# A decoder kernel on one core: second self-attention turned one pair later, latent value products of two steps joined

## The chip, the cores and the metric

One core of a Trainium2 chip runs the whole program. The metric is the device time of one execution in microseconds (us), lower being better. TensorE is PE in the profile (PEld its weight loads), VectorE is DVE, ScalarE is ACT, GpSimd is POOL, SyncE is SP and issues all transfers.

## What is computed

The reference is a decoder of two layers on x of shape (4, 256, 256) with a context of shape (4, 256, 64). Each sublayer adds its result on the layer norm of x to x. The change touches two sublayers of the second layer:

```python
# self-attention, 16 heads of 16
scores = jnp.einsum('bthd,bshd->bhts', q, k) * softmax_scale
attn = jax.nn.softmax(scores, axis=-1)
ctx = jnp.einsum('bhts,bshd->bthd', attn, v)
return ctx.reshape(b, s, d) @ out_w.T + out_b
# latent attention, 16 heads, keys and values are the rotated context of 64 columns
scores = jnp.einsum('bhsr,bhlr->bhsl', q_r, k_r)
attn = jax.nn.softmax(scores, axis=-1)
ctx_c = jnp.einsum('bhsl,bld->bhsd', attn, kv_r)
```

Ahead of them stand the first layer (gated chunked attention, cross-attention, a mixture), behind them a feed-forward layer with experts.

## The kernel before, in words

The five engines each run one hand-written order of instructions and meet at semaphores. The second layer's two attentions go over TensorE like this.

**Self-attention.** The work is cut into 32 pairs of heads, K = 0 to 31, eight to a batch b (k = K mod 8). For each K, TensorE's loop (the one with `ALL + 3`) issues, in this order: the scores of pair K (`pair_scores`, L2256, tiles of 32 rows); the turn of pair K - 2 (`pair_turn`, L2269, eight transposes, full array); a quarter of the projections of the next batch in k = 0 to 3 (`project`, L2127 for queries, keys and values, L2133 for turning the values); the output projection of the batch before at k = 4 (`project_out`, L2294); the turn of its layer norm at k = 7 (`ln_turn`, L1844); and at even K the value products of four heads (`quad_values`, L2284, tiles of 32 columns). Softmax runs beside this: DVE takes row maxima (L1189) and reciprocals (L1193), ACT the exponentials and their sums (L1690), POOL the scaling (`normalise`, L742), and after the turn ACT and DVE each empty one bank of turned probabilities (L1685, L1198). The turn of a pair waits for POOL's scaling of it and for the emptying of the bank that the pair before filled. At k = 3 DVE also copies the turned values (`value_rows`, L1180) ahead of its bank copy. At k = 4 DVE adds the output projection to x (`attend_self`, L1210) and takes statistics (L847 to L854), POOL raises the variance to a power (`ln_power`, L667), and at k = 5 DVE finishes the norm (`ln_apply`, L862 to L868), behind that step's maxima and copy. ACT's evictions of the projections are `next_columns` (L1657, L1662, L1666).

**Latent attention.** 16 chunks n of two steps each, s = 0 to 31. TensorE's loop issues for each s: the scores (`step_scores`, L2359, full array); the value products of step s - 2 (`step_values`, L2381, tiles of 64 columns, two side by side); the first half of the turn of step s - 1 (`step_turn`, L2370); a tile of the query product of a later chunk (`latent_tile`, L2311), the second half of the turn; and then at even s the keys' product (`latent_query`, L2346), at odd s another tile. POOL scales (`scaled`, L780) and adds rotated parts (`rotated`, L772 and L773); ACT empties the turned banks (`turned`, L1741) and the value products (`attended`, L1747).

In the code quoted below only these functions matter.

Of the kernel before, what the change touches and what calls it, by code (L numbers as in the profile page):

```python
# [12 lines left out]
P = 128  # L13
# [20 lines left out]
ALL = PAIRS * B  # L34
OUT_AT = 4
LN_AT = 7
# [7 lines left out]
TILES = 2 * Q2 // P  # L44
A_AT = 24

WEIGHTS = "GGGGGGGGAAAAAAAAAAAAAAAAMMMM"
# [30 lines left out]
def last_use(p):  # L78

    return max(n for n in range(CHUNKS) if chunk(n)[0] == p)  # L80


# [120 lines left out]
def decoder(nc, a, out):  # L203
    with ExitStack() as kept:
# [36 lines left out]
        with ExitStack() as at_end:  # L241
            UE_hi = passing(at_end, "UE_hi", [P, KT, E6, 2, I6], F32R)
            passing(at_end, "l_places", [P, 3584])
            shared_lo = passing(at_end, "shared_lo", [P, SF, D], F32R)
        work = sb("work", [P, 9216])
# [8 lines left out]
        with ExitStack() as last:  # L254
# [38 lines left out]
        lat2 = work[:, 3 * T:4 * T].rearrange("p (t c) -> p t c", t=NT)  # L293
        lat = sb("lat", [P, NT, XC])
        latT = sb("latT", [P, T])

# [47 lines left out]
        a_q = work[:, 0:1024].rearrange("p (j m t) -> p j m t", j=2, m=KT)  # L344
        a_k = [work[:, at:at + 1024].rearrange("p (o m t) -> p o m t", o=2, m=KT) for at in (1024, 7744)]
        a_vT = work[:, 2048:2560].rearrange("p (m t) -> p m t", m=KT)
# [3 lines left out]
                 .rearrange("p o (g c) -> p o g c", g=4)[:, :, :, 0:D1] for n in range(TB * KT)] for at in (2560, 3616)]  # L350
        a_p = work[:, 4672:7744].rearrange("p (n t s) -> p n t s", n=6, t=TB)
        a_cT = HN[:, TB:2 * TB, :]
        a_pT = big[:, 8192:12288].rearrange("p (n l t) -> p n l t", n=8, l=TB)
        a_nm = sb("a_nm", [P, 6, TB])
        a_sum = sb("a_sum", [P, 6, TB])
        a_rc = sb("a_rc", [P, 6, TB])
        AS = [b[:, :].rearrange("p (t s) -> p t s", t=TB) for b in (bank[2], bank[3], bank[0], bank[6])]
# [301 lines left out]
        def _(pool):  # L659
# [78 lines left out]
            def normalise(K):  # L738

                pool.wait_ge(as_rc, K + 1)  # L740
                for n in (2 * K, 2 * K + 1):
                    nc.gpsimd.tensor_tensor(a_p[:, n % 6], a_p[:, n % 6],  # L742
                                            a_rc[:, n % 6, :].unsqueeze(2).broadcast_to([P, TB, S]), ALU.mult).then_inc(ap_ok, 1)

# [93 lines left out]
        def _(v):  # L838
# [344 lines left out]
            def attend_rows(K):  # L1183

                b, k = divmod(K, PAIRS)
                for n in (2 * K, 2 * K + 1):
                    if K < ALL:
                        v.wait_ge(as_mm, n + 1)
                        nc.vector.tensor_reduce(a_nm[:, n % 6, :], AS[n % 4], AX_X, ALU.max, negate=True).then_inc(as_nm, 1)  # L1189
                    if 1 <= K <= ALL and n == 2 * K:  # L1190
                        two = slice((2 * K - 2) % 6, (2 * K - 2) % 6 + 2)
# [21 lines left out]
            value_rows(0)  # L1213
            for K in range(ALL + 2):
                if K == PAIRS:
                    v.wait_ge(x_bias, 2)
                attend_rows(K)
# [216 lines left out]
        def _(act):  # L1434
# [245 lines left out]
            def attend_exps(K):  # L1680

                b, k = divmod(K, PAIRS)
                if 2 <= K <= ALL + 1:
                    act.wait_ge(at_mm, 2 * (K - 2) + 1)
                    nc.scalar.copy(a_pT[:, 2 * ((K - 2) % 4)], AT[0]).then_inc(at_ev, 1)  # L1685
                for n in (2 * K, 2 * K + 1):
                    if K < ALL:
                        act.wait_ge(as_nm, n + 1)
                        for t in range(TB):
                            ins = nc.scalar.activation(a_p[:, n % 6, t, :], AS[n % 4][:, t, :], ACT.Exp,  # L1690
                                                       bias=a_nm[:, n % 6, t:t + 1], accum_out=a_sum[:, n % 6, t:t + 1])
# [23 lines left out]

            for K in range(ALL + 2):
                attend_exps(K)
# [20 lines left out]
            def turned(s, j):  # L1738

                act.wait_ge(lt_mm, 2 * s + j + 1)  # L1740
                nc.scalar.copy(l_pT[:, j], LT[j]).then_inc(lt_ok, 1)  # L1741

            def attended(s):

                p, b = step(s)
                act.wait_ge(lv_mm, s + 1)
                nc.scalar.copy(l_cT[:, p, b * S:b * S + S], LC[:, s % 2, :]).then_inc(lc_ok, 1)  # L1747
# [14 lines left out]
            for s in range(STEPS + 2):  # L1762
# [71 lines left out]
        def _(pe):  # L1834
# [426 lines left out]
            def pair_turn(K):  # L2261

                for i, n in enumerate((2 * K, 2 * K + 1)):
                    pe.wait_ge(ap_ok, n + 1)
                    if K:
                        pe.wait_ge((at_ev, at_od)[i], K)
                    for l in range(TB):
                        for t in range(TB):
                            ins = nc.tensor.transpose(AT[i][:, l, t * P:t * P + P], a_p[:, n % 6, t, l * P:l * P + P], ident[:, :])  # L2269
                    ins.then_inc(at_mm, 1)  # L2270
# [92 lines left out]
            def step_turn(s, j):  # L2363
# [7 lines left out]
                ins.then_inc(lt_mm, 1)  # L2371

            def step_values(s):

                b = step(s)[1]
                pe.wait_ge(lt_ok, 2 * s + 2)
                if s >= 2:
                    pe.wait_ge(lc_ok, s - 1)
                for l in range(TB):
                    for j in range(2):  # L2380
                        ins = mm(LC[XC * j:XC * j + XC, s % 2, :], lat[:, TB * b + l, :], l_pT[:, j, l, :],  # L2381
                                 start=(l == 0), stop=(l == TB - 1))
                ins.then_inc(lv_mm, 1)

            def latent_out(t):

                pe.wait_ge(lc_ok, (27, 28, 31, 32)[t // TB])
                if t >= 2:
# [43 lines left out]
            for s in range(STEPS + 2):  # L2432
                if s < STEPS:
                    step_scores(s)
                if s >= 2:
                    step_values(s - 2)
# [91 lines left out]
```

## Time and profile before

| what | value |
|---|---|
| median of 3 runs | 934.17 us (933.75 to 935.42) |
| the profiled execution | 932.5 us, span of the trace 930.5 us |
| self-attention, first scores to last output projection | 444.4 to 567.4 us |
| latent attention's loop | 584.8 to 797.4 us |
| mean granted clock of TensorE | 0.993 of full speed |

In the rows, L and a number is the line of the kernel; the instruction's output and inputs stand as out<-in; x is a count; in brackets stands how long the engine had been idle and what released it.

### The profile page before, as it was taken

Reading aid. Unit: us, or ns where it says so; the run is one execution under the profiler, and the core shown is the slowest. Engines: PE = TensorE matmul, PEld = TensorE weight load, DVE = VectorE, ACT = ScalarE, POOL = GpSimd, SP = SyncE. Lnnn points to the kernel's source line nnn. Section 1 sums busy time; section 2 is a strip of 40 time slices with the busy share of each in tenths; the row PEclk is TensorE's granted clock in tenths of the full one; section 3 lists DMA queues with packets and bytes.
Section 4 is the critical chain, followed back from the end, with each engine's and each line's share of the span. In section 5 each row is a group of like instructions: output and inputs, shape, how many; then the busy total and the mean of one; then the engine's idle time right before and its main releaser. Section 6 shows DMA issues by size and latency. Waiting matters only on the chain.

```text
span 930.5 us, 16788 instructions
## 1 busy us (share of the span) xinstructions
PE 885.0 (95%) x5636; PEld 743.0 (80%) x5636; DVE 609.8 (66%) x1621; ACT 480.9 (52%) x1582; POOL 357.0 (38%) x304
## 2 busy tenths in 40 slices
PE   5999999999999999998999987899999999989998
PEld 4899999999999888786666655577777767789997
DVE  6577776777765375532556776766676753488887
ACT  3655655656562022334787782466666664443332
POOL 2243343333330010003456685667776663720000
PEclk9999999999999999999999999999999999989999
DMA  4011010110224103300000000000100110000000
GB/s 133 32 32 63 31 63 31 42 51 31 74 95 143 68 1 135 160 35 1 1 1 2 1 2 1 0 2 1 61 31 1 46 46 1 1 1 13 12 11 11
DMA packets 12277, 34.11 MB, mean 37 GB/s; under 512 B 2680, under 2 KB 7800, under 8 KB 11200
## 3 DMA queue, kind: packets, MB, share of 16 engines
q1 hardware_dynamic: 12224, 33.42, 10.2%
q8 instruction: 32, 0.52, 0.2%
q14 instruction: 21, 0.17, 0.1%
HBM read 32.36 MB, written 1.05 MB: 36 GB/s over the span
## 4 chain that ended last, share of the span: by engine, by line
PE 81%; DVE 8%; ACT 4%; POOL 3%; issue 3%; DMA 0%; SPq 0%; DVEq 0%; POOLq 0%; ACTq 0%
PE bank L1890 14%; PE bank L2407 7%; PE bank L2311 7%; PE bank L2000 5%; PE bank L2346 5%; PE bank L1902 4%; PE bank L2487 3%; PE bank L1938 3%; PE bank L2370 3%; PE bank L2381 3%; PE bank L2391 3%; PE bank L2359 3%; PE bank L1926 3%; PE bank L1913 3%; POOL work L742 2%
## 5 line engine op out<-in xcount | busy, mean ns | idle before, releaser
L690 POOL TENSOR_TENSOR norm<-norm,half 128x8 f32<-128x8 f32 x32 | 52.6, 1643 | 142.4 <-DVE norm L903 142.4
L1890 PE MATMUL bank<-W_hi,H_hi 128*128 128x384 f32 x256 | 94.2, 368 | 0.7 <-DVE H_lo L887 0.7
L780 POOL TENSOR_TENSOR work<-work,l_rc 128x512 f32<-128x512 f32 x64 | 65.3, 1042 | 63.5 <-DVE l_rc L1260 63.5
L1890 PE MATMUL bank<-W_hi,H_lo 128*128 128x384 f32 x256 | 86.9, 339 | 0.0
L1890 PE MATMUL bank<-W_lo,H_hi 128*128 128x384 f32 x256 | 86.8, 339 | 0.0
L1734 ACT ACTIVATE work<-bank,l_nm 128x256 f32<-128x256 f32 x128 | 58.9, 472 | 48.6 <-DVE l_nm L1254 48.2
L742 POOL TENSOR_TENSOR work<-work,a_rc 128x512 f32<-128x512 f32 x64 | 65.3, 1041 | 47.0 <-DVE a_rc L1193 46.7
L1254 DVE TENSOR_REDUCE l_nm<-bank 128x2 f32<-128x512 f32 x64 | 41.2, 686 | 46.7 <-PE bank L2359 46.7
L1487 ACT COPY work<-bank 128x512 f32<-128x512 f32 x64 | 37.5, 587 | 55.2 <-PE bank L1913 55.2
L667 POOL TENSOR_TENSOR ln_r<-ln_var,half 128x2 f32<-128x2 f32 x24 | 16.8, 698 | 125.1 <-DVE ln_var L854 125.1
L1690 ACT ACTIVATE work<-bank,a_nm 128x256 f32<-128x256 f32 x128 | 60.0, 502 | 6.9 <-DVE a_nm L1189 6.6
L1189 DVE TENSOR_REDUCE a_nm<-bank 128x2 f32<-128x512 f32 x64 | 43.1, 676 | 29.6 <-PE bank L2256 29.3
L1480 ACT ACTIVATE sq_out<-work 128x128 f32<-128x128 f32 x128 | 38.6, 303 | 39.9 <-DVE work L952 38.7
L2000 PE MATMUL bank<-o_w,big 128*128 128x256 f32 x256 | 58.7, 382 | 0.2 <-DVE X L1114 0.2
L2000 PEld LDWEIGHTS bank<-o_w,big 128*128 128x128 f32 x256 | 47.3, 190 | 8.1 <-issue 1.8
L1890 PEld LDWEIGHTS bank<-W_hi,H_hi 128*128 128x128 f32 x256 | 49.1, 192 | 3.3 <-issue 2.7
L1890 PEld LDWEIGHTS bank<-W_lo,H_hi 128*128 128x128 f32 x256 | 49.2, 192 | 0.7
L1890 PEld LDWEIGHTS bank<-W_hi,H_lo 128*128 128x128 f32 x256 | 48.8, 190 | 0.0
L1224 DVE TENSOR_TENSOR work<-bank,big 128x1024 f32<-128x1024 f32 x32 | 38.9, 1220 | 12.2 <-POOL work L773 8.4
L2311 PE MATMUL bank<-x_hi,A_hi 128*128 128x512 f32 x96 | 42.6, 444 | 4.5 <-DVE work L1224 2.3
L1805 ACT CAST act_hi<-work 128x256 fp32r<-128x256 f32 x48 | 19.5, 406 | 51.3 <-DVE work L1367 51.2
L673 POOL TENSOR_TENSOR W_lo<-HN,W_hi 128x1024 fp32r<-128x1024 f32 x14 | 33.5, 2389 | 32.4 <-ACT W_hi L1448 32.4
(260 smaller groups left out, 2644.2 us busy)
## 6 DMA issues: line engine op xcount, KB each, us to landing
HN<-in_w_head SPq DMA_DIRECT2D x14, 512.0 KB, 3.2
work<-in_qkv_b SPq DMA_DIRECT2D x16, 192.0 KB, 3.5
o_w<-in_o_w SPq DMA_DIRECT2D x1, 2048.0 KB, 10.1
big<-in_wq SPq DMA_DIRECT2D x1, 2048.0 KB, 11.9
o_w<-in_wo_T SPq DMA_DIRECT2D x1, 2048.0 KB, 16.8
big<-in_e_gu SPq DMA_DIRECT2D x1, 2048.0 KB, 7.5
work<-in_wkc SPq DMA_DIRECT2D x1, 1536.0 KB, 7.2
big<-in_qr_T SPq DMA_DIRECT2D x1, 1536.0 KB, 6.6
```

The costliest lines, as they stand in the source:

```text
L690: nc.gpsimd.tensor_tensor(norm[:, 1, a, :], norm[:, 0, a, :], half[:, 0:NT], ALU.pow).then_inc(ss_pow, 1)
L742: nc.gpsimd.tensor_tensor(a_p[:, n % 6], a_p[:, n % 6], a_rc[:, n % 6, :].unsqueeze(2).broadcast_to([P, TB, S]), ALU.mult).then_inc(ap_ok, 1)
L780: nc.gpsimd.tensor_tensor(l_p[:, n], l_p[:, n], l_rc[:, n, :].unsqueeze(2).broadcast_to([P, TB, S]), ALU.mult).then_inc(lp_ok, 1)
L1189: nc.vector.tensor_reduce(a_nm[:, n % 6, :], AS[n % 4], AX_X, ALU.max, negate=True).then_inc(as_nm, 1)
L1254: nc.vector.tensor_reduce(l_nm[:, (2 * s + j) % 4, :], LS[j], AX_X, ALU.max, negate=True).then_inc(ls_nm, 1)
L1690: ins = nc.scalar.activation(a_p[:, n % 6, t, :], AS[n % 4][:, t, :], ACT.Exp, bias=a_nm[:, n % 6, t:t + 1], accum_out=a_sum[:, n % 6, t:t ...
L1734: ins = nc.scalar.activation(l_p[:, n, t, :], LS[j][:, t, :], ACT.Exp, bias=l_nm[:, n, t:t + 1], accum_out=l_sum[:, n, t:t + 1])
L1890: ins = mm(PJ[t % 3][:, 0:3 * D0], x_part[:, k, cols], w_part[:, j, k, 0:3 * D0], start=(k == 0 and m == 0), stop=(k == KT - 1 and m == 2))
L2000: ins = mm(bank[t % 2][:, 0:D], outT[:, h, t * P:t * P + P], o_w[:, h, :], start=(h == 0), stop=(h == H0 - 1))
L2311: ins = mm(LQ[i % 2][:, :], a_part[:, p % 2, k, o * P:o * P + P], x_part[:, k, 512 * c:512 * c + 512], start=(k == 0 and m == 0), stop=(k ...
L2346: ins = mm(LU[:, :], Gw[:, chunk(n)[0], o, :], l_rot[:, o, :], start=(o == 0), stop=(o == TILES - 1))
L2407: ins = mm(EG[u % 2][:, gu, :], w_part[:, k, gu, :], x_part[:, k, ds(b * S, S)], start=(k == 0 and m == 0), stop=(k == KT - 1 and m == 2))
```

## The change

Two rings grow and two orders move. The turn of a pair comes three pairs after its scores (`BEHIND = 3`) and not two, so the ring of probabilities holds 8 heads and not 6. The value products of four heads stand at odd K. The projections of the next batch stand at k = 0, 2, 3, 4, the output projection at k = 5, DVE's value rows at k = 4, its norm's end at k = 6; the turn of the norm stays at k = 7. The second buffer of keys moves to a part of `o_w` that is free then. In latent attention the value products of a chunk's two steps are issued together at odd s for the first 13 chunks, emptied by one ACT copy of 512 columns instead of two of 256, and the turned probabilities have two buffers; the last three chunks stay as they were. A later stage's `shared_lo` moves to the place of `latT`.

```diff
-OUT_AT = 4
+OUT_AT = 5
+BEHIND = 3
+RING = 8
+PROJECTED = (0, 2, 3, 4)
 LN_AT = 7
...
+JOINED = CHUNKS - 3
...
+def attended_by(s):
+
+    return s // 2 + 1 if s < 2 * JOINED else JOINED + s - 2 * JOINED + 1
...
-        a_k = [work[:, at:at + 1024].rearrange("p (o m t) -> p o m t", o=2, m=KT) for at in (1024, 7744)]
+        a_k = [work[:, 1024:2048].rearrange("p (o m t) -> p o m t", o=2, m=KT),
+               o_w[:, H0 // 2:H0 // 2 + 4, :].rearrange("p (o m) t -> p o m t", o=2)]
...
-        l_pT = work[:, 6656:7680].rearrange("p (j l t) -> p j l t", j=2, l=TB)
+        l_pT = work[:, 6656:8704].rearrange("p (n j l t) -> p n j l t", n=2, j=2, l=TB)
...
-                if b < B - 1 and k == 3:
+                if b < B - 1 and k == 4:
                     value_rows(b + 1)
-                if 2 <= K <= ALL + 1:
-                    v.wait_ge(at_mm, 2 * (K - 2) + 2)
-                    nc.vector.tensor_copy(a_pT[:, 2 * ((K - 2) % 4) + 1], AT[1]).then_inc(at_od, 1)
+                if BEHIND <= K < ALL + BEHIND:
+                    v.wait_ge(at_mm, 2 * (K - BEHIND) + 2)
+                    nc.vector.tensor_copy(a_pT[:, 2 * ((K - BEHIND) % 4) + 1], AT[1]).then_inc(at_od, 1)
...
-                if 2 <= K <= ALL + 1:
-                    act.wait_ge(at_mm, 2 * (K - 2) + 1)
-                    nc.scalar.copy(a_pT[:, 2 * ((K - 2) % 4)], AT[0]).then_inc(at_ev, 1)
+                if BEHIND <= K < ALL + BEHIND:
+                    act.wait_ge(at_mm, 2 * (K - BEHIND) + 1)
+                    nc.scalar.copy(a_pT[:, 2 * ((K - BEHIND) % 4)], AT[0]).then_inc(at_ev, 1)
...
-                    if n == 2 * K and b and k == 3:
+                    if n == 2 * K and b and k == 4:
                         context_columns(b - 1, 1)
-                    if n == 2 * K and k == 7:
-                        context_columns(b, 0)
-                if b < B - 1 and k < 3:
-                    next_columns(b + 1, k)
+                    if n == 2 * K and b and k == 0:
+                        context_columns(b - 1, 0)
+                if b < B - 1 and k in PROJECTED[0:3]:
+                    next_columns(b + 1, PROJECTED.index(k))
...
+            def chunk_attended(n):
+
+                p, c = chunk(n)
+                act.wait_ge(lv_mm, n + 1)
+                nc.scalar.copy(l_cT[:, p, 2 * S * c:2 * S * c + 2 * S], LC[:, :, :].rearrange("p n t -> p (n t)")).then_inc(lc_ok, 1)
...
-                if s >= 2:
+                if s >= 3 and s % 2 and (s - 3) // 2 < JOINED:
+                    chunk_attended((s - 3) // 2)
+                if s - 2 >= 2 * JOINED:
                     attended(s - 2)
...
-            for K in range(ALL + 3):
+            for K in range(ALL + BEHIND + 1):
                 b, k = divmod(K, PAIRS)
                 if K < ALL:
                     pair_scores(K)
-                if 2 <= K <= ALL + 1:
-                    pair_turn(K - 2)
-                if b < B - 1 and k < 4:
-                    project(b + 1, k)
+                if BEHIND <= K < ALL + BEHIND:
+                    pair_turn(K - BEHIND)
+                if b < B - 1 and k in PROJECTED:
+                    project(b + 1, PROJECTED.index(k))
...
-                if K >= 4 and K % 2 == 0:
-                    quad_values(K // 2 - 2)
+                if K >= BEHIND + 2 and (K - BEHIND) % 2 == 0:
+                    quad_values((K - BEHIND) // 2 - 1)
                 if K == ALL:
                     pe.wait_ge(as_exp, H1 * B)
                     latent_tile(0, 0)
-                if K == ALL + 1:
+                if K == ALL + 2:
...
-            def step_values(s):
+            def value_products(s):
 
                 b = step(s)[1]
...
+            def chunk_values(n):
+
+                pe.wait_ge(lt_ok, 4 * n + 4)
+                if n:
+                    pe.wait_ge(lc_ok, n)
+                value_products(2 * n)
+                value_products(2 * n + 1).then_inc(lv_mm, 1)
...
-                if s >= 2:
+                if s >= 3 and s % 2 and (s - 3) // 2 < JOINED:
+                    chunk_values((s - 3) // 2)
+                if s - 2 >= 2 * JOINED:
                     step_values(s - 2)
```

## Rows read from the trace of the kernel before

**Rows 1.** The page's first section: busy time of each engine.

```profile
PE 885.0 (95%) x5636; PEld 743.0 (80%) x5636; DVE 609.8 (66%) x1621; ACT 480.9 (52%) x1582; POOL 357.0 (38%) x304
```

**Rows 2.** By stretch: PE, PEld, DVE, ACT, POOL busy, granted clock, DMA.

```profile
531.00:566.00 35.00, 31.77 (x268) 20.75 (x267) 24.77 (x50) 26.37 (x93) 26.53 (x27) 1.00 0.01 1
588.00:590.00 2.00, 1.70 (x6) 1.38 (x7) 2.00 (x4) 1.13 (x5) 0.00 (x0) 0.78 0.00 0
590.00:594.00 4.00, 4.00 (x9) 1.81 (x7) 2.70 (x5) 1.61 (x6) 2.91 (x3) 0.68 0.00 0
600.00:760.00 160.00, 160.00 (x906) 113.57 (x904) 110.45 (x165) 102.01 (x313) 108.07 (x90) 1.00 0.06 23
```

**Rows 3.** Timeline of PE (start, us, ...), pairs 13 to 15.

```profile
491.20 1.13 PE L2256 MATMUL bank<-work 32*128 32x256 f32 x8
492.26 1.09 PE L2269 MATMUL bank<-ident,work 128*128 128x128 f32 x8
493.29 1.13 PE L2256 MATMUL bank<-work 32*128 32x256 f32 x8
494.35 0.66 PE L2269 MATMUL bank<-ident,work 128*128 128x128 f32 x4
...
495.34 0.66 PE L2269 MATMUL bank<-ident,work 128*128 128x128 f32 x4 [0.34 <-POOL work L742]
495.93 1.07 PE L2284 MATMUL bank<-big,work 128*32 128x256 f32 x16
496.93 1.13 PE L2256 MATMUL bank<-work 32*128 32x256 f32 x8
```

**Rows 4.** Timeline of PE, pair 12: its turn and the output projection.

```profile
486.98 0.66 PE L2269 MATMUL bank<-ident,work 128*128 128x128 f32 x4
487.91 0.63 PE L2269 MATMUL bank<-ident,work 128*128 128x128 f32 x4 [0.28 <-DVE big L1198]
488.38 1.89 PE L2294 MATMUL bank<-a_ow,HN 128*128 128x256 f32 x8
```

**Rows 5.** Timeline of ACT: eviction of the second batch's keys.

```profile
451.29 1.94 ACT L1662 ACTIVATE work<-bank,a_bs,a_par 128x256 f32<-128x256 f32 x4
```

**Rows 6.** Timeline of DVE: two layer norms at the ends of attention.

```profile
490.30 0.69 DVE L1210 TENSOR_TENSOR X<-X,bank 128x512 f32<-128x512 f32 x1 [0.69 <-PE bank L2294]
...
494.41 0.89 DVE L864 TENSOR_TENSOR ln_t<-ln_t,ln_var 128x2 f32<-128x2 f32 x1
...
495.53 0.73 DVE L868 TENSOR_SCALAR HN<-X,ln_mv,ln_rstd 128x256 f32<-128x256 f32 x2
...
572.09 2.25 DVE L864 TENSOR_TENSOR ln_t<-ln_t,ln_var 128x2 f32<-128x2 f32 x1
574.37 1.19 DVE L865 SCALAR_TENSOR_TENSOR ln_rstd<-ln_t,ln_r 128x2 f32<-128x2 f32 x1
```

**Rows 7.** Timeline of PE in the latent loop, steps 1 and 10.

```profile
594.85 0.28 PE L2359 MATMUL bank<-lat_lo,l_u 128*128 128x256 f32 x1
...
594.97 0.60 PE L2370 MATMUL bank<-ident,work 128*128 128x128 f32 x4
595.32 0.48 PE L2311 MATMUL bank<-x_hi,A_hi 128*128 128x512 f32 x1
...
650.35 0.28 PE L2359 MATMUL bank<-lat_lo,l_u 128*128 128x256 f32 x1
650.56 1.08 PE L2381 MATMUL bank<-work,lat 128*64 128x256 f32 x8
651.58 0.66 PE L2370 MATMUL bank<-ident,work 128*128 128x128 f32 x4
651.99 0.48 PE L2311 MATMUL bank<-x_hi,A_hi 128*128 128x512 f32 x1
```

**Rows 8.** The page's costliest groups: a product of 256 columns in the full array.

```profile
L2000 PE MATMUL bank<-o_w,big 128*128 128x256 f32 x256 | 58.7, 382 | 0.2 <-DVE X L1114 0.2
```

**Rows 9.** Timeline of POOL in the latent loop, scaling of step 9.

```profile
648.61 2.03 POOL L780 TENSOR_TENSOR work<-work,l_rc 128x512 f32<-128x512 f32 x2
```

More of the change, by code:

```diff
@@ L242, in decoder @@
             UE_hi = passing(at_end, "UE_hi", [P, KT, E6, 2, I6], F32R)
-            passing(at_end, "l_places", [P, 3584])
-            shared_lo = passing(at_end, "shared_lo", [P, SF, D], F32R)
         work = sb("work", [P, 9216])
@@ L294, in decoder @@
         lat = sb("lat", [P, NT, XC])
+        with ExitStack() as late:
+            shared_lo = passing(late, "shared_lo", [P, SF, D], F32R)
         latT = sb("latT", [P, T])
@@ L350, in decoder @@
                  .rearrange("p o (g c) -> p o g c", g=4)[:, :, :, 0:D1] for n in range(TB * KT)] for at in (2560, 3616)]
-        a_p = work[:, 4672:7744].rearrange("p (n t s) -> p n t s", n=6, t=TB)
+        a_p = work[:, 4672:4672 + RING * TB * S].rearrange("p (n t s) -> p n t s", n=RING, t=TB)
         a_cT = HN[:, TB:2 * TB, :]
         a_pT = big[:, 8192:12288].rearrange("p (n l t) -> p n l t", n=8, l=TB)
-        a_nm = sb("a_nm", [P, 6, TB])
-        a_sum = sb("a_sum", [P, 6, TB])
-        a_rc = sb("a_rc", [P, 6, TB])
+        a_nm = sb("a_nm", [P, RING, TB])
+        a_sum = sb("a_sum", [P, RING, TB])
+        a_rc = sb("a_rc", [P, RING, TB])
         AS = [b[:, :].rearrange("p (t s) -> p t s", t=TB) for b in (bank[2], bank[3], bank[0], bank[6])]
@@ L741, in normalise @@
                 for n in (2 * K, 2 * K + 1):
-                    nc.gpsimd.tensor_tensor(a_p[:, n % 6], a_p[:, n % 6],
-                                            a_rc[:, n % 6, :].unsqueeze(2).broadcast_to([P, TB, S]), ALU.mult).then_inc(ap_ok, 1)
+                    nc.gpsimd.tensor_tensor(a_p[:, n % RING], a_p[:, n % RING],
+                                            a_rc[:, n % RING, :].unsqueeze(2).broadcast_to([P, TB, S]), ALU.mult).then_inc(ap_ok, 1)
             def latent_input_lo(b):
@@ L1213, in _ @@
             value_rows(0)
-            for K in range(ALL + 2):
+            for K in range(ALL + BEHIND):
                 if K == PAIRS:
@@ L1689, in attend_exps @@
                         for t in range(TB):
-                            ins = nc.scalar.activation(a_p[:, n % 6, t, :], AS[n % 4][:, t, :], ACT.Exp,
-                                                       bias=a_nm[:, n % 6, t:t + 1], accum_out=a_sum[:, n % 6, t:t + 1])
+                            ins = nc.scalar.activation(a_p[:, n % RING, t, :], AS[n % 4][:, t, :], ACT.Exp,
+                                                       bias=a_nm[:, n % RING, t:t + 1], accum_out=a_sum[:, n % RING, t:t + 1])
                         ins.then_inc(as_exp, 1)
-                    if n == 2 * K and b and k == 3:
+                    if n == 2 * K and b and k == 4:
                         context_columns(b - 1, 1)
-                    if n == 2 * K and k == 7:
-                        context_columns(b, 0)
-                if b < B - 1 and k < 3:
-                    next_columns(b + 1, k)
+                    if n == 2 * K and b and k == 0:
+                        context_columns(b - 1, 0)
+                if b < B - 1 and k in PROJECTED[0:3]:
+                    next_columns(b + 1, PROJECTED.index(k))
                 if 1 <= b < B and k == LN_AT:
@@ L1714, in fused_hi @@
                 nc.scalar.copy(A_hi[:, p % 2, k, :], A[:, p, k, :]).then_inc(ah_ok, 1)
-            for K in range(ALL + 2):
+            for K in range(ALL + BEHIND):
                 attend_exps(K)
@@ L1740, in turned @@
                 act.wait_ge(lt_mm, 2 * s + j + 1)
-                nc.scalar.copy(l_pT[:, j], LT[j]).then_inc(lt_ok, 1)
+                nc.scalar.copy(l_pT[:, s % 2, j], LT[j]).then_inc(lt_ok, 1)
+            def chunk_attended(n):
+                p, c = chunk(n)
+                act.wait_ge(lv_mm, n + 1)
+                nc.scalar.copy(l_cT[:, p, 2 * S * c:2 * S * c + 2 * S], LC[:, :, :].rearrange("p n t -> p (n t)")).then_inc(lc_ok, 1)
             def attended(s):
                 p, b = step(s)
-                act.wait_ge(lv_mm, s + 1)
+                act.wait_ge(lv_mm, attended_by(s))
                 nc.scalar.copy(l_cT[:, p, b * S:b * S + S], LC[:, s % 2, :]).then_inc(lc_ok, 1)
@@ L2268, in pair_turn @@
                         for t in range(TB):
-                            ins = nc.tensor.transpose(AT[i][:, l, t * P:t * P + P], a_p[:, n % 6, t, l * P:l * P + P], ident[:, :])
+                            ins = nc.tensor.transpose(AT[i][:, l, t * P:t * P + P], a_p[:, n % RING, t, l * P:l * P + P], ident[:, :])
                     ins.then_inc(at_mm, 1)
@@ L2371, in step_turn, with step_values @@
                 ins.then_inc(lt_mm, 1)
-            def step_values(s):
+            def value_products(s):
                 b = step(s)[1]
-                pe.wait_ge(lt_ok, 2 * s + 2)
-                if s >= 2:
-                    pe.wait_ge(lc_ok, s - 1)
                 for l in range(TB):
                     for j in range(2):
-                        ins = mm(LC[XC * j:XC * j + XC, s % 2, :], lat[:, TB * b + l, :], l_pT[:, j, l, :],
+                        ins = mm(LC[XC * j:XC * j + XC, s % 2, :], lat[:, TB * b + l, :], l_pT[:, s % 2, j, l, :],
                                  start=(l == 0), stop=(l == TB - 1))
-                ins.then_inc(lv_mm, 1)
+                return ins
+            def chunk_values(n):
[4 more added lines that the diff above has]
+                value_products(2 * n + 1).then_inc(lv_mm, 1)
+            def step_values(s):
+                pe.wait_ge(lt_ok, 2 * s + 2)
+                pe.wait_ge(lc_ok, attended_by(s - 2))
+                value_products(s).then_inc(lv_mm, 1)
             def latent_out(t):
-                pe.wait_ge(lc_ok, (27, 28, 31, 32)[t // TB])
+                pe.wait_ge(lc_ok, attended_by((STEPS - 6, STEPS - 5, STEPS - 2, STEPS - 1)[t // TB]))
                 if t >= 2:
```

5 lines of the change are left out of this document (2 added, 3 removed).

## The prediction

> **What bounds the kernel now.** I read the page's busy times first: PE is busy for 885.0 of 930.5 us, the next engine for 609.8 [rows 1]. So time can only be won where PE stands still or where its own work shrinks. Then the stretches that the change touches [rows 2]. In self-attention from 531 to 566 us PE is busy for 31.8 of 35, while ACT has 26.4 and POOL 26.5; in latent attention from 600 to 760 us it is busy for all 160 of 160. The first stage has stops to remove, the second none: there only PE's work counts.
>
> The timeline shows the stops. A turn of eight transposes takes 1.03 us to the next start (492.26 to 493.29), scores 1.06 (493.29 to 494.35), quad values 1.00 (495.93 to 496.93). The turn at 494.35 goes in two halves, the second from 495.34, released by POOL's scaling, and takes 1.58 [rows 3]. So 0.55 us is lost. The pattern comes where a short pair (scores and turn, 2.09) leaves POOL too little time: counted in the same way, 0.5 in pair 6; in pairs 8, 14, 15, 22 and 23 0.50, 0.55, 0.70, 0.55, 0.69, together 3.0; from pair 24 on 0.52, 0.15, 0.87, 0.55, 1.47 and 0.55, together 4.1. Three other splits are DVE's: in pairs 4, 12 and 20 its copy stands behind the value rows [rows 4], 0.47 each.
>
> **Part 1, the deeper turn.** PE's work is the same: 32 scores, turns, 16 quads, the projections. POOL's scaling gets one more pair, at least 2.09 us, where the stops were 0.15 to 1.47, so all POOL stops go, 7.1 behind pair 8. What takes their place:
>
> - *Value rows.* They and the order around them move together, from k = 3 to 4. Three stops of 0.47 stay; nothing changes.
> - *The start.* Pair 1 has nothing behind its scores. The keys' projection moves to k = 2, and its eviction on ACT takes 1.94 [rows 5], behind pair 2's exponentials. Until then PE has only scores and a turn, 2.0, so the values' projection waits about 1.6, and quads and pair 4 queue behind it. Against that stand two old waits there and the stop of pair 6. By this chain PE reaches pair 7 some 1.7 earlier, but owes a turn and a quad, 2.05: 0.3 lost. The ends are 0.5 won and 2.0 lost (all that is owed).
> - *The norm's turn.* This is the cost that the change adds. The output projection moves from k = 4 to 5, DVE's norm with it, but the turn of the norm stays at k = 7. Before, `attend_self` starts at 490.30, the next scores at 491.20, and HN is done at 495.53 + 0.73 = 496.26, 5.06 behind those scores [rows 3, 6]. That chain now hangs on k = 5, so HN comes 5.06 behind the scores of k = 6. PE is there after 2.09, then scores and turn 2.0, so 4.1: a wait of 1.0 in batches 1 and 2. In batch 3 POOL also has the low parts of A in its queue, 1 us each, and I take 1.7. Together 3.7; the ends are 0 and the price of rival F. Behind the waiting transposes PE has one quad and the next scores, and ACT its copies of the norm's columns. POOL's power now stands ahead of the scaling of k = 5, not 4; a turn needs that scaling only three pairs later, so this hides, and would cost 0.7 in each batch if it didn't.
> - *ACT.* In batch 3 it is busy for 26.4 of 35 us [rows 2], and over the four pairs in which it also rounds A it is about as loaded as PE. Scores wait only for the exponentials of two pairs before, so I take nothing, at most 1.0 in all. Its context columns move with the quads, one pair later, in front of the same readers: 0. The last context column is still waited for, as now (0.5). One wait for the norm's columns at pair 16 shrinks by 0.25.
> - *Moved buffers, bigger rings.* Same instructions, same bytes, no DMA moved: 0. The start of the latent loop is a chain from the last output projection through the norm and comes whole.
>
> By parts: start -0.3; pairs 8 to 23: 3.0 + 0.25 - 2.0 = 1.2; pairs 24 to the end: 4.1 - 1.7 = 2.4. **3.3 us won.**
>
> **Part 2, joined values.** A step with value products takes from the last scores' start to the tile 650.35 to 651.99 = 1.64; step 1, which has none, 594.85 to 595.32 = 0.47 [rows 7]. So a block costs 1.17. Its four pairs of products cost 0.216 a pair when nothing is switched: eight products of this width span 1.89 [rows 4], less the last one's own 0.38 [rows 8], over seven. That is 0.86, and 0.30 is what going to tiles of 64 columns and back costs (0.09 of it is the step from 650.35 to 650.56, 0.21 where scores and a transpose stand 0.12 apart, 594.85 to 594.97). Joined, one block in two goes: 13 x 0.30 = 3.9. If the added products come at the block's mean pace, (1.08 - 0.38) / 3 = 0.23, it is 3.1. I take 3.9 because the spacing inside the block settles after its first pair.
>
> A rule speaks for less. The Trainium skill (TensorEngine Tiling (Array Packing), Key Properties) says that a change of mode drains the array; TensorE: Matmul & The Clock Gate (Step-by-step: what each phase is for) puts a drain at about 128 cycles. As an estimate from those pages two drains are 0.11 us, 13 of them 1.4, and the whole gain 4.7. The trace has more than that around each block, and the rows decide.
>
> Can POOL still follow? The joined block stands at odd s, so even steps get 1.17 shorter (the block) and odd ones 0.86 longer. The tightest scaling is step 9's: it starts at 648.61, its first half ends near 649.63 [rows 9], its turn starts at 651.58 [rows 7]: 1.9 spare. The chain that keeps POOL busy until then begins at step 8's scores; PE's way from there to that turn shrinks by 1.17 for the even step, grows by 0.86 in the odd one and loses the block of 1.17 ahead of the turn itself, 1.5 less in all, so some 0.4 is left. No wait, if that holds; each loss of it would show in two of the 13 chunks. ACT's one copy of 512 columns for two of 256 is less work, beside PE. **3.9 us won.**
>
> **Sum.** 3.3 + 3.9 = 7.2. The profiled execution took 932.5 (span 930.5 and 2.0 around it), so 925.3. The median of the runs stands 1.7 above it: **927.0**. A difference under 0.2% (1.9 us) can't be told from none here.
>
> **Rivals.**
> A, the forecast: 924.5 to 929.5, chance 0.52.
> B, the norm isn't late: DVE gets its turn sooner since its reductions are no longer behind POOL's stops. For it: its chain has idle stretches. Against: 5.06 was measured behind full steps. Then 3.7 more, 923.3; chance 0.14.
> C, joining saves nothing, because the cost sits at each product or PE finds POOL late at even steps: 927.0 + 3.9 = 930.9; 0.12. For it: only 0.4 us is spare. Against: rows 7.
> D, the self-attention gives nothing, ACT (26.4 of 35 [rows 2]) or the start taking it: 927.0 + 3.3 = 930.3; 0.10.
> E, neither: the stops only move: 934.2; 0.05.
> F, slower. The norm's chain holds PE longer at k = 7. One of its DVE operations took 0.89 beside the scaling, but 2.25 in the last norm, and the next one 1.19, where between 495.30 and 495.53 it took at most 0.23 [rows 6]. That is 2.3 more each time. And the clock: after PE had stood idle ahead of 588.3 the granted clock fell to 0.78 and 0.68 of full speed [rows 2], that is to the 1.2 GHz level for part of it, at 2 x 0.22 + 4 x 0.32 = 1.7 us. Three norms: 3 x (2.3 + 1.7) = 12.0, 939.0. It decides from 2.5 us extra at each norm. Against: with PE's stops of before the clock stays at 1.00 from 531 to 566 [rows 2]. Chance 0.07.
> The Trainium skill (SBUF — State Buffer, Who interferes with whom) names the mechanism: a DVE operation with two SBUF inputs is blocked for the whole of a GpSimd operation that reads SBUF. By that rule the wait is as long as what POOL has just begun; the trace agrees (0.89 and 2.25 for the same size).
>
> **How the numbers follow.** The likeliest is A, 927.0. Faster by over 0.2%: A, B, C, D = 0.88. Within: E, 0.05. Slower: F, 0.07. The range leaves out E and F and takes in the ends of the terms: below, B with the fall of the clock avoided, 923.3 - 1.7 = 921.6; above, C or D with 0.6 more from the start. So 921.5 to 931.5.
>
> **What would show it.** In the profile after: no turn (the transposes) split by POOL's scaling behind pair 8, three still split by DVE's copy; the norm's transposes at k = 7 waiting for DVE HN, about 1 us in each of three batches; a wait for ACT's keys eviction near the start of about 1.6; self-attention 3.3 shorter from first scores to last output projection. The latent loop (584.8 to 797.4 before) is 3.9 shorter, 0.30 in each of 13 chunks, with sixteen products in a block at odd steps and POOL never named ahead of a turn. I am wrong if the norm's wait is 0 or above 2, if a chunk isn't shorter, or if ACT is named ahead of scores.

## The result, and the profile after

| | before | after |
|---|---|---|
| median | 934.48 us (933.75 to 935.42, 4 runs) | 927.18 us (925.76 to 927.80, 4 runs) |
| profiled execution, its span | 932.5, 930.5 | 925.76, 923.8 |
| self-attention, first scores to last output projection | 121.38 | 118.76 |
| last output projection to the latent loop | 19.05 | 19.04 |
| latent loop, first scores to output tile 4 | 212.57 | 208.90 |

The ratio is 0.9919, 95% interval 0.9902 to 0.9936: 7.3 us faster by the medians, 6.7 by the two traces. Of the 6.7 the self-attention gave 2.6 and the latent loop 3.7. The other 0.4 stands partly ahead of the change (first scores start 0.37 later) and partly behind it (0.8 less there), in stretches whose work is the same; there the granted clock fell for longer or shorter (one fall from 831.5 to 838.3 before, from 828.8 to 832.2 after).

The page's busy times, after. They answer to [rows 1]:

```profile
PE 878.0 (95%) x5636; PEld 743.2 (80%) x5636; DVE 608.0 (66%) x1621; ACT 481.1 (52%) x1569; POOL 357.1 (39%) x304
```

PE has the same 5636 matmuls and 7.0 us less busy time. By stretch, 3.6 of that are the loop's (206.9 before, 203.3 after), so its gain is less work time and not less idle time. ACT has 13 instructions fewer, one copy for two in 13 chunks.

Timeline of PE after (start, us, engine, line, operation, count, idle ahead of it and what ended that), the start of self-attention:

```profile
452.91 1.09 PE L2287 MATMUL bank<-ident,work 128*128 128x128 f32 x8
455.51 1.99 PE L2145 MATMUL bank<-HT,a_w 128*128 128x256 f32 x8 [1.51 <-ACT o_w L1672]
```

This is the wait for the keys' eviction. The first turn (L2287) starts at 452.91 and the values' projection 2.60 later. A turn with full-array work behind it takes 0.93 when nothing is late (453.36 to 454.29 in keys_at_1 below; 1.03 holds where tiles of 32 follow), so 1.7 is lost. No row of PE in self-attention names POOL any more.

The same view, pairs 13 to 15, against [rows 3]:

```profile
495.52 1.10 PE L2287 MATMUL bank<-ident,work 128*128 128x128 f32 x8
497.59 0.63 PE L1862 MATMUL bank<-ident,HN 128*128 128x128 f32 x4 [0.97 <-DVE HN L878]
```

The turn isn't split any more, and the norm's transposes (L1862) come 2.07 behind its start where 0.93 would do: the new wait, 1.14. The one at 528.11 is the same (0.98 on its row). The batch's stop from [rows 4] is still there:

```profile
489.09 0.63 PE L2287 MATMUL bank<-ident,work 128*128 128x128 f32 x4 [0.27 <-DVE big L1208]
```

In the last batch both kinds of stop meet:

```profile
550.56 0.65 PE L2287 MATMUL bank<-ident,work 128*128 128x128 f32 x4
551.53 0.63 PE L2287 MATMUL bank<-ident,work 128*128 128x128 f32 x4 [0.31 <-DVE big L1208]
...
553.49 0.63 PE L1862 MATMUL bank<-ident,HN 128*128 128x128 f32 x4 [1.33 <-DVE HN L878]
```

From 550.56 to 553.49 is 2.93, 2.0 more than the undisturbed 0.93, some 0.5 of it in the split turn. Why DVE is late shows in its own timeline, next to POOL's:

```profile
548.50 1.03 DVE L864 TENSOR_SCALAR ln_var<-ln_mv 128x2 f32<-128x2 f32 x1
...
551.48 0.89 DVE L874 TENSOR_TENSOR ln_t<-ln_t,ln_var 128x2 f32<-128x2 f32 x1
...
552.60 0.74 DVE L878 TENSOR_SCALAR HN<-X,ln_mv,ln_rstd 128x256 f32<-128x256 f32 x2
```

```profile
548.50 1.00 POOL L765 TENSOR_TENSOR A_lo<-big,A_hi 128x384 fp32r<-128x384 f32 x1
549.61 0.70 POOL L677 TENSOR_TENSOR ln_r<-ln_var,half 128x2 f32<-128x2 f32 x1
```

DVE's addition on two elements a row takes 1.03 us and ends when POOL's piece of `A_lo` does; in the other batches, without that piece, the same line takes 0.17 (at 493.38 and 523.91), 0.86 less. POOL's power (L677) ends at 550.31, a microsecond before DVE begins to finish the norm (L872, at 551.31), so the power isn't what holds it. DVE is never idle from 548.50 on, and whatever it does behind the long addition comes later by that much. HN is ready at 553.34, 5.93 behind the scores of pair 30 (547.41), where the first batch needs 5.07 (492.37 to 497.44): the difference is the same 0.86.

PE's waits in the self-attention by releaser (us, times, longest) sum it up:

```profile
PE bank L1862 <- DVE HN L878: 3.3, 3, 1.3
PE bank L2145 <- ACT o_w L1672: 1.5, 1, 1.5
PE bank L2287 <- DVE big L1208: 1.1, 4, 0.3
```

These are the three norms, the keys, and four turns split by DVE's copy: three behind the value rows and the one at 551.53.

The latent loop, PE after, steps 9 and 10 (the joined block stands at the odd one):

```profile
640.51 0.28 PE L2377 MATMUL bank<-lat_lo,l_u 128*128 128x256 f32 x1
640.72 1.95 PE L2396 MATMUL bank<-work,lat 128*64 128x256 f32 x16
642.60 0.66 PE L2388 MATMUL bank<-ident,work 128*128 128x128 f32 x4
643.01 0.48 PE L2329 MATMUL bank<-x_hi,A_hi 128*128 128x512 f32 x1
...
647.15 0.28 PE L2377 MATMUL bank<-lat_lo,l_u 128*128 128x256 f32 x1
647.27 0.60 PE L2388 MATMUL bank<-ident,work 128*128 128x128 f32 x4
647.63 0.48 PE L2329 MATMUL bank<-x_hi,A_hi 128*128 128x512 f32 x1
```

Last scores to tile is 2.50 with sixteen products and 0.48 with none, so the joined block costs 2.02. Before, a block of eight cost 1.17 twice [rows 7]. The saving is 0.3 a chunk; from one chunk's first scores to the next chunk's it is 0.28 (12.73 before, 12.45 after). In the view by groups (count, busy us, mean ns, idle) the value products fell from 34.7 us busy to:

```profile
L2396 PE MATMUL bank<-work,lat 128*64 128x256 f32 x256 | 31.8, 387 | 2.2 <-ACT work L1751 2.2
```

PE's waits in the whole loop (line waited for by, us, times, longest) say that POOL is never late:

```profile
PE bank L2329 <- DVE work L1234: 2.3, 1, 2.3
PE bank L2396 <- ACT work L1751: 2.2, 3, 1.3
PE bank L2420 <- DVE X L1275: 0.9, 1, 0.9
PE bank L1862 <- DVE HN L878: 0.2, 1, 0.2
```

These four were there before with nearly the same sizes.

### The profile page after: what moved, and what is told of

Same layout as the page of the kernel before. It is cut to its first block, busy times and chain, and to the rows that moved or that the text cites. A ratio compares the mean times of both kernels' runs of the same rounds, so it can differ in the third digit from the quotient of the medians.

```text
span 923.8 us, 16763 instructions
## 1 busy us (share of the span) xinstructions
PE 878.0 (95%) x5636; PEld 743.2 (80%) x5636; DVE 608.0 (66%) x1621; ACT 481.1 (52%) x1569; POOL 357.1 (39%) x304
## 3 DMA queue, kind: packets, MB, share of 16 engines
HBM read 32.36 MB, written 1.05 MB: 36 GB/s over the span
## 4 chain that ended last, share of the span: by engine, by line
PE 83%; DVE 8%; ACT 5%; issue 3%; POOL 1%; DMA 0%; SPq 0%; DVEq 0%; POOLq 0%; ACTq 0%
PE bank L1908 14%; PE bank L2436 7%; PE bank L2329 7%; PE bank L2018 5%; PE bank L2364 5%; PE bank L1920 4%; PE bank L2518 3%; PE bank L1956 3%; PE bank L2420 3%; PE bank L1944 3%; PE bank L2396 3%; PE bank L2377 3%; PE bank L2388 3%; PE bank L1931 3%; ACT work L1700 2%
## 5 line engine op out<-in xcount | busy, mean ns | idle before, releaser
L677 POOL TENSOR_TENSOR ln_r<-ln_var,half 128x2 f32<-128x2 f32 x24 | 16.8, 701 | 126.3 <-DVE ln_var L864 126.2
```

## The experiments

Every run is compared with the kernel before on its own chip. Stretches come from one trace each; the account below goes by them, as executions of one kernel differ by more than most of these edits are worth (attn_only: 928.5 to 935.1 in ten runs). "Pairs 0 to 24" is from the first scores to those of pair 24; "tail" from there to the last output projection; "free stretch" from there to the latent loop.

| run | median us | ratio, interval | pairs 0 to 24 | tail | free stretch | loop |
|---|---|---|---|---|---|---|
| before | | | 86.89 | 34.50 | 19.05 | 212.57 |
| after | 927.18 | 0.9919, 0.9902 to 0.9936 | 84.93 | 33.83 | 19.04 | 208.90 |
| attn_only | 929.73 | 0.9956, 0.9939 to 0.9973 | 84.91 | 33.80 | 19.04 | 212.55 |
| joined_only | 930.33 | 0.9958, 0.9941 to 0.9975 | 86.88 | 34.50 | 20.75 | 208.90 |
| split_block | 929.81 | 0.9955, 0.9938 to 0.9972 | 84.94 | 33.81 | 19.05 | 212.84 |
| quads_first | 925.82 | 0.9907, 0.9890 to 0.9923 | 84.07 | 34.76 | 19.04 | 208.95 |
| keys_at_1 | 926.03 | 0.9923, 0.9897 to 0.9948 | 83.38 | 33.81 | 19.06 | 208.88 |
| low_late | 926.84 | 0.9919, 0.9892 to 0.9947 | 84.94 | 33.13 | 20.62 | 208.91 |
| norm_at_1 | 928.83 | 0.9936, 0.9914 to 0.9958 | 82.62 | 37.80 | 20.73 | 208.95 |
| combined | 925.50 | 0.9898, 0.9873 to 0.9923 | 81.66 | 34.88 | 20.72 | 208.94 |
| mixed | 925.34 | 0.9902, 0.9882 to 0.9921 | 81.64 | 34.69 | 21.97 | 208.95 |
| keys_low | 924.67 | 0.9896, 0.9878 to 0.9914 | 83.38 | 32.98 | 20.75 | 208.92 |

**One part alone.** In attn_only the products stay apart; in joined_only the self-attention keeps its old depth and places.

```diff
-JOINED = CHUNKS - 3
+JOINED = 0
```
```diff
-OUT_AT = 5
-BEHIND = 3
+OUT_AT = 4
+BEHIND = 2
-PROJECTED = (0, 2, 3, 4)
+PROJECTED = (0, 1, 2, 3)
...
-                if b < B - 1 and k == 4:
+                if b < B - 1 and k == 3:
                     value_rows(b + 1)
```

> The self-attention part of the change alone: no chunk is joined (JOINED = 0), so each step has its own block of value products as before, with the two buffers of turned probabilities kept. My theory (the parts add up, 3.65 us of the gain are the joined products): first scores to last output projection as in the changed kernel, 118.8 us against 121.4 before; latent loop 212.6 us from its first scores to the fifth output tile, as before, not 208.9; in all about 2.6 us under the kernel before, or 4.3 if the last clock fall is a short one again. Rival (the deeper turn lets the latent loop start with other engines ahead and helps it): loop clearly under 212.6.

> The joined value products alone: self-attention with its turn two pairs behind, projections at k = 0 to 3, output projection at k = 4, value rows at k = 3, context columns at k = 3 and 7, as before; the ring of probabilities stays at 8 and the second keys' buffer in o_w. My theory: self-attention 121.4 us (moved buffers and a larger ring cost nothing), latent loop 208.9; 3.6 us under the kernel before. Rival (the two parts need each other, POOL is late at even steps without the earlier start): loop over 210, with POOL named ahead of the turns.

The parts don't touch each other: self-attention 118.71 in one and 121.38 in the other, the loop 212.55 and 208.90, each within 0.1 of the kernel that has the same part. The ratios give 4.1 us (2.5 to 5.7) and 3.9 (2.3 to 5.5); the traces' 2.7 and 3.7 lie within these intervals.

**Where the joined block's gain sits.** split_block keeps sixteen products a chunk, one ACT copy and both buffers, but puts the first half of the next turn between the two eights, so that PE goes to 64-column tiles and back twice.

```diff
                 value_products(2 * n)
+                step_turn(2 * n + 2, 0)
                 value_products(2 * n + 1).then_inc(lv_mm, 1)
```

> The changed kernel with the joined block cut in two by half a turn: products of step 2n, first half of the turn, products of step 2n + 1, all still at the odd step, one ACT copy of 512 columns kept. My theory (what joining saves is one change of PE's tile shape to 64 columns and back in each chunk, 0.28 us): the loop goes back by 13 x 0.28 = 3.6 to about 212.5 us, the whole run to about 3.6 us over the changed kernel. Rival (the saving comes from ACT's single copy, or from the even step being free of products): the loop stays at 208.9.

The loop takes 212.84, 3.94 more than with one block: 0.30 for each of 13 chunks, the whole gain. So the gain is the change of tile shape. ACT's fewer copies, which split_block keeps, give nothing that PE feels. Timeline of PE, split_block:

```profile
642.84 0.66 PE L2388 MATMUL bank<-ident,work 128*128 128x128 f32 x4
643.42 1.08 PE L2396 MATMUL bank<-work,lat 128*64 128x256 f32 x8
644.44 0.50 PE L2329 MATMUL bank<-x_hi,A_hi 128*128 128x512 f32 x1
...
645.92 0.60 PE L2388 MATMUL bank<-ident,work 128*128 128x128 f32 x4
646.28 0.48 PE L2329 MATMUL bank<-x_hi,A_hi 128*128 128x512 f32 x1
```

The turn at 642.84 stands between two blocks and takes 0.58 to the next start, the one at 645.92 among full-array work 0.36: 0.22 of the 0.30.

**The norm's wait.** quads_first lets PE do the quad values before the norm's transposes at k = 7.

```diff
+                if K >= BEHIND + 2 and (K - BEHIND) % 2 == 0:
+                    quad_values((K - BEHIND) // 2 - 1)
                 if 1 <= b < B and k == LN_AT:
                     pe.wait_ge(ao_read, b)
                     ln_turn(4, b - 1, bank[1], 0, 0)
-                if K >= BEHIND + 2 and (K - BEHIND) % 2 == 0:
-                    quad_values((K - BEHIND) // 2 - 1)
```

> The changed kernel with the quad of value products ahead of the turn of the norm at k = 7, where PE waits 1.0, 1.0 and 2.0 us for DVE's normed rows. My theory (the wait is the norm's chain hung on the output projection at k = 5, and PE has 1.0 us of ready work behind it): each wait shrinks by the quad's 1.0, one more change of tile shape costs 0.1 to 0.15 each time, so self-attention is 2.6 us shorter, 116.2. Rival (the wait is not on the path, since ACT or DVE then hold the following scores): self-attention within 0.5 us of 118.8, and ACT or DVE named ahead of scores or turns in the two pairs behind.

My theory failed: self-attention takes 118.83 where 116.2 was expected. Nothing is won. Timeline of PE, quads_first:

```profile
496.71 1.07 PE L2302 MATMUL bank<-big,work 128*32 128x256 f32 x16
497.92 0.63 PE L1862 MATMUL bank<-ident,HN 128*128 128x128 f32 x4
...
501.44 1.97 PE L2145 MATMUL bank<-HT,a_w 128*128 128x256 f32 x8 [0.81 <-ACT HT L1718]
...
537.17 1.13 PE L2274 MATMUL bank<-o_w,work 32*128 32x256 f32 x8 [0.39 <-ACT work L1700]
...
553.75 0.63 PE L1862 MATMUL bank<-ident,HN 128*128 128x128 f32 x4 [0.33 <-DVE HN L878]
...
555.61 0.63 PE L2287 MATMUL bank<-ident,work 128*128 128x128 f32 x4 [0.79 <-DVE big L1208]
```

The wait at the transposes shrinks, by starts to 0.2, 0.04 and 0.4. But in the first of the three batches ACT, which copies the norm's columns behind them, is late for the next projection by 0.81. The second batch has no such projection behind it, and pairs 0 to 24 take 0.86 less; but the tail takes 0.93 more, since ACT is now late in the last batch (0.23, 0.39 and 0.20 idle ahead of a turn and two scores, where the changed kernel has 0.18 once). In the last batch DVE's copy splits the next turn, and that costs what the transposes gained. So none of the three waits was PE's own to give: the rival, that ACT or DVE then hold what follows, held.

norm_at_1 puts each norm's transposes two pairs later, at k = 1 of the batch behind (POOL's and ACT's reading of them with them).

```diff
-                if 1 <= b < B and k == LN_AT:
-                    pe.wait_ge(ao_read, b)
-                    ln_turn(4, b - 1, bank[1], 0, 0)
+                if b >= 2 and k == 1:
+                    pe.wait_ge(ao_read, b - 1)
...
+                    ln_turn(4, b - 2, bank[1], 0, 0)
```

> The changed kernel with PE's turn of the norm moved from k = 7 to k = 1 of the batch behind (two pairs later, the free slot of bank 1), ACT's and POOL's parts of it behind it. My theory (PE waits at k = 7 only because the chain through DVE ends 5.06 us behind the scores of k = 6): the three waits of 1.03, 1.03 and 2.0 us are gone. As putting the quads first showed, DVE is then late with its bank copy at the next turn, 0.4 each in batches 1 and 2 and up to 1 in batch 3: self-attention 116.4 us against 118.8. Rival (the whole wait goes over to DVE's copy, the engine behind it being the bound): 118.3 or more, with turns split by DVE's copy for as long as the norm's wait was.

Pairs 0 to 24 take 2.31 less; one norm's transposes, about 0.56 of work, moved from there to the tail, so 1.75 of stops went. The tail takes 3.97 more, and self-attention 120.43 where 116.4 was expected. Timeline of PE, then of DVE, norm_at_1:

```profile
552.62 0.66 PE L2288 MATMUL bank<-ident,work 128*128 128x128 f32 x4
555.65 0.63 PE L2288 MATMUL bank<-ident,work 128*128 128x128 f32 x4 [2.37 <-DVE big L1208]
...
558.67 1.72 PE L2288 MATMUL bank<-ident,work 128*128 128x128 f32 x8
```

```profile
550.84 0.84 DVE L872 SCALAR_TENSOR_TENSOR ln_t<-ln_r 128x2 f32<-128x2 f32 x1
551.71 0.96 DVE L874 TENSOR_TENSOR ln_t<-ln_t,ln_var 128x2 f32<-128x2 f32 x1
...
554.82 0.68 DVE L1208 COPY big<-bank 128x512 f32<-128x512 f32 x1
```

DVE does the last norm between two bank copies either way, and PE, no longer stopped ahead of it, now meets the second of them: a row with 2.37 idle, 2.7 by the starts, in place of 2.0 in two pieces. Behind it the granted clock is at 0.50, the 1.2 GHz level, from 556.7 to 560.0, and the eight transposes at 558.67 take 1.72 for 1.09. By starts the 3.97 are: 1.5 of the clock, 0.7 of this longer stop, 1.3 of three stops for DVE and ACT earlier in the batch (at 530.00, 537.87 and 542.33), and the moved transposes. So the wait went over to DVE's copy in the last batch, as the rival said, and the fall of the clock was in neither.

**The other two suspected costs.** keys_at_1 projects the keys one pair earlier; low_late puts two of POOL's four pieces of `A_lo` behind its last scaling.

```diff
-PROJECTED = (0, 2, 3, 4)
+PROJECTED = (0, 1, 3, 4)
```
```diff
-                if A_AT < K <= A_AT + 4:
-                    fused_lo((K - A_AT - 1) // KT, (K - A_AT - 1) % KT)
+                if A_AT < K <= A_AT + 2:
+                    fused_lo(0, K - A_AT - 1)
...
+            for k in range(KT):
+                fused_lo(1, k)
```

> The changed kernel with the projections of the next batch at k = 0, 1, 3, 4 instead of 0, 2, 3, 4: the keys' eviction on ACT then has two pairs before the values' projection needs it. My theory (the 1.67 us stop at the start of self-attention is that eviction): the first seven pairs take 1.4 to 1.7 us less than 20.86, and the two later stops of 0.24 at the same place go; self-attention about 117.0 against 118.8. Rival (PE then waits for the queries' eviction or for scores' exponentials instead): within 0.4 us of 118.8.

> The changed kernel with two of POOL's four low parts of A taken out of batch 3's pairs and put behind the last scaling. My theory (the third norm waits 2.0 us and not 1.0 because POOL's low parts lie between DVE's statistics and POOL's power and hold DVE's small operations): that wait falls to 1.0 to 1.2, from pair 24 to the last output projection 33.0 us against 33.83. Rival (DVE's order alone makes the wait, or ACT is late in batch 3): 33.6 or more, wait near 2.0.

keys_at_1: self-attention 117.19, 1.57 less, 0.84 of it ahead of pair 7, where 1.4 to 1.7 was expected, and the rest in the next two batches. PE's row of the values' projection, keys_at_1, has no wait for ACT any more, but half of it stands at the turned values now, behind the next eviction (L1676):

```profile
453.36 1.10 PE L2287 MATMUL bank<-ident,work 128*128 128x128 f32 x8
454.29 1.89 PE L2145 MATMUL bank<-HT,a_w 128*128 128x256 f32 x8
...
458.98 0.66 PE L2151 MATMUL bank<-ident,work 128*128 128x128 f32 x4 [0.71 <-ACT work L1676]
```

Its ratio, 0.9923, doesn't tell it from the change (0.9919).

low_late: the tail is 0.70 shorter. DVE's addition is back at 0.17. The long operation beside POOL's scaling, which each of the three norms has once in the kernel after (0.89 in L874), falls one operation earlier here and takes 1.04 (DVE, low_late; its lines stand two further down):

```profile
548.56 0.17 DVE L866 TENSOR_SCALAR ln_var<-ln_mv 128x2 f32<-128x2 f32 x1
...
550.50 1.04 DVE L874 SCALAR_TENSOR_TENSOR ln_t<-ln_r 128x2 f32<-128x2 f32 x1
551.58 0.16 DVE L876 TENSOR_TENSOR ln_t<-ln_t,ln_var 128x2 f32<-128x2 f32 x1
```

The two together take 0.16 more than in the kernel after (0.14 and 0.89), the addition 0.86 less: 0.70, the whole gain of the tail. The median didn't follow; in this run's trace the free stretch took 1.6 more (below).

**Put together.** combined has low_late, norm_at_1 and the keys' new place in the first batch; mixed the same with the last norm's transposes back at k = 7 of the last batch; keys_low only keys_at_1 and low_late. The lines shown are mixed's.

```diff
+NORM_AT = {17: 0, 25: 1, 31: 2}
...
+                if K in NORM_AT:
+                    latent_columns(NORM_AT[K], bank[1])
```

> The changed kernel with all three: norm's turn at k = 1 of the batch behind, keys projected at k = 1 in batch 0 alone, two low parts of A behind the last scaling. If the three costs are apart: 1.6 (start) + 2.4 (norm) + 0.5 (low parts) = 4.5, self-attention 114.3 us, the run about 922.7. If they share one cover (DVE's order around the norm): start and one other alone, 116.5 and 925.

> As the combined kernel (first two norms' turns one pair into the batch behind, value-keys' projection at the second pair of the first batch, two of POOL's part-precision pieces behind its last scaling), but the third norm's turn is back at the eighth pair of the last batch, so that its stop stands ahead of the last turn and not behind it. Theory (the third norm's chain on DVE keeps DVE's copy of the last turn waiting, and TensorE's 2.4 us stop there was only moved): pair 24 to the last output projection 33.1 as with low_late instead of 34.9, pair 0 to pair 24 81.7 as with combined, self-attention 114.8; median about 923.5 if no fall of the clock comes in the free stretch behind it, 925.2 if one does. Rival (the batch's last pairs have no slack wherever the norm's turn stands): tail 34.9, self-attention 116.5, median 925.5.

> Value-keys' projection at the second pair in every batch and two of POOL's part-precision pieces behind its last scaling, the norms' turns as in the changed kernel. If the two gains add: self-attention 117.2 - 0.7 = 116.5, median about 925.4 with the free stretch at 19.05. If the clock falls in the free stretch behind the self-attention, as it did in low_late and combined and not in keys_at_1, that stretch is 20.7 and the median 927: then a shorter stop ahead of it is what brings the fall, and not chance.

combined: self-attention 116.54, so the three costs are not apart (114.3) but share a cover (116.5). mixed: 116.33, the tail 34.69 where 33.1 was expected, so the rival held: the last batch has no slack for the second norm's transposes. Timeline of PE, mixed:

```profile
529.01 0.63 PE L2291 MATMUL bank<-ident,work 128*128 128x128 f32 x4 [0.34 <-DVE big L1211]
...
536.89 1.06 PE L2291 MATMUL bank<-ident,work 128*128 128x128 f32 x8 [0.52 <-ACT big L1698]
...
541.36 1.13 PE L2278 MATMUL bank<-o_w,work 32*128 32x256 f32 x8 [0.32 <-ACT work L1703]
```

By the starts around them the stops are 0.6, 0.6 and 0.4, where keys_low has none, none and 0.25; with some 0.5 of moved work, less 0.1 in turns that now stand ahead of full-array work, that is the 1.7 by which the two tails differ. ACT has by its timeline the second norm's columns to copy here, in the batch in which it also rounds A, and two of the three stops name ACT; the first is DVE's copy. keys_low: the two gains add, self-attention 116.35, median 924.67, ratio 0.9896. By their ratios it and combined and mixed are 9.2 to 9.7 us faster than the kernel before; their intervals overlap with that of the change itself, so that they beat it rests on the stretches of the traces, 2.4 us in self-attention for keys_low.

**The free stretch.** It has the same instructions in all kernels, and takes 19.05, or 1.6 to 2.9 more. PE's last norm transposes in it and a stretch of 2 us behind them (its length, then busy times of PE, PEld, DVE, ACT, POOL, then the granted clock), first the kernel before, then joined_only, whose self-attention is as long:

```profile
576.47 0.63 PE L1844 MATMUL bank<-ident,HN 128*128 128x128 f32 x4 [2.90 <-DVE HN L868]
578.00:580.00 2.00, 2.00 (x7) 0.96 (x6) 0.71 (x1) 0.50 (x2) 1.27 (x1) 1.00 0.00 0
```

```profile
577.05 0.63 PE L1862 MATMUL bank<-ident,HN 128*128 128x128 f32 x4 [2.90 <-DVE HN L878]
578.00:580.00 2.00, 2.00 (x4) 0.68 (x3) 1.29 (x2) 0.79 (x2) 1.06 (x1) 0.50 0.00 0
```

Both stand idle for 2.9 us ahead of the last norm's transposes; in joined_only the clock is then at 0.50, the 1.2 GHz level, and 1.7 us are lost. The run keys_low was to tell whether a shorter stop ahead brings the fall. The clock fell there, and in low_late, norm_at_1, combined and mixed (where it cost 2.9 us), and not in after, attn_only, split_block, keys_at_1 and quads_first; but joined_only has the stops of the kernel before and fell too. So the stops ahead don't decide alone, and what does is open. Such a fall may be why the median of low_late doesn't show its 0.7; only one execution of each kernel has a trace, so that isn't shown.

## Why the prediction was right, and where it was off

The forecast was A, 927.0; measured 927.18. That the two medians meet within 0.2 is in part luck. Against its own profiled execution the forecast was 7.2 less, and the traces have 6.7, of which only 6.3 are the two parts' (2.6 for 3.3, 3.7 for 3.9); the other 0.4 comes from stretches that nobody touched. And the median stands 1.4 above the profiled execution, where 1.7 was taken over from before. What held is the mechanism: POOL's stops went, the norms' waits took their place, and the price of the joined blocks sits at the change of tile shape.

*The start, -0.3.* PE reached pair 7 1.76 earlier (1.7 predicted) and owed a turn and a quad, 2.05. The wait for the keys' eviction was 1.7, for about 1.6.

*Pairs 8 to 23, +1.2.* At pair 24 PE is 1.96 ahead. It had 1.76 at pair 7 and by then has paid the owed quad, 1.0; so 1.2 came in between: 3.0 of POOL's stops gone, two norm waits of 1.14 (1.0 predicted), the value rows' stops still there. The wait for the norm's columns at pair 16 went as a whole, 0.5 by the starts (501.21 to 502.62 before, 500.21 to 501.14 after), where 0.25 was counted: two errors that cancel. Rival B, that the norm isn't late, failed: the chain from the scores to HN is as long as before, 5.07.

*Pairs 24 to the end, +2.4.* This is the term that was mis-sized. The tail won 0.67, and with the owed turn of 1.05 that makes 1.7. Two prices were off. The norm's stop was put at 1.7 and is 2.0, some 0.5 of it a turn split by DVE's copy, which I hadn't foreseen. ACT was put at nothing, at most 1.0. By the starts it costs 0.24 ahead of the scores of pair 29 (0.18 idle on the row at 542.35), and another 0.24 goes around the output projection at 544.51; ACT's copy that the projection waits for, L1688, runs from 543.84 to 544.37. That ACT would be named ahead of scores was one of my signs of being wrong, and it came, small. That POOL's pieces of A_lo lengthen the norm's wait was right in kind and is shown by low_late, 0.7 of it; the way, through DVE's addition on two elements a row, was not in the prediction, which had them in POOL's queue.

*Joined values, +3.9.* It gave 3.7: 0.28 a chunk for the 0.30 worked out from the rows. That the price sits at the change of tile shape is shown by split_block; POOL with its 0.4 to spare was never late (rival C). By the rule of the Trainium skill (TensorEngine Tiling (Array Packing), Key Properties, priced by TensorE: Matmul & The Clock Gate, Step-by-step: what each phase is for) this part would have given 1.4, an estimate. The direction is the rule's; a chunk shows 0.28 to 0.30 where two such drains make 0.11 by that estimate, and the measurement decides.

*Rivals D and E.* Both parts gave, so neither holds.

*Rival F.* The mechanism is real where a piece of POOL's falls on the chain (1.03 for 0.17), but it costs 0.86 once, not 2.3 a norm, and no clock fall followed inside self-attention. norm_at_1 shows what its second half would have been: a stop of 2.37 and then a fall that cost 1.5. The Trainium skill (SBUF — State Buffer, Who interferes with whom) says that a DVE copy or `tensor_scalar` in its two-port mode contends with GpSimd as well as one with two SBUF inputs; the row at 548.50 is such a `tensor_scalar` and fits, though no row shows in which mode it ran.

## What to carry to other kernels

Here the pipeline was made one step deeper, and the stops of the engine that was late went. But every chain that hangs on a moved step and ends at a fixed place got that much less time: count each of them (here three norm waits gave back 4.3 of the 7.1 us of stops). Before such a wait is filled with other work, look at who stands behind the waiting instruction; all three waits here only moved to ACT and DVE. Group work by tile shape on TensorE: in this kernel each block of 64-column tiles between full-array work cost about 0.30 us beside its products, with eight products in it or with sixteen.

## What I had not expected of the hardware

A DVE operation on 128x2 elements with a single tensor input took 1.03 us beside a GpSimd one and 0.17 without it. And around the same idle stretch of 2.9 us of PE the clock falls in the traces of six kernels and not in those of six others, at 1.6 us or more, which is as much as most single edits here are worth.
